# Windowed attention over 13 tiles: seven rounds in place of eight, and 21 idle products

**Profile.** How to read it: one execution, slowest core, us unless ns; L and a number is a source line. 1 busy time by engine, 2 the same in 40 slices (tenths; PEclk the granted TensorE clock), 3 DMA queues, 4 the chain that set the end, 5 groups by cost and what they waited for, 6 DMA issues and landing times.

```text
span 121.2 us, 3999 instructions; the slowest of 8 cores (119.8 to 121.2 us)
## 1 busy us (share of the span) xinstructions
PE 105.7 (87%) x1698; PEld 97.9 (81%) x1698; DVE 75.7 (62%) x164; ACT 58.2 (48%) x109; POOL 62.1 (51%) x70
## 2 busy tenths in 40 slices
PE   0013598999999999999999999999999999999990
PEld 0012696899989999888898889999999999887890
DVE  1057759488128940399165936982995699787542
ACT  4036799399651963347773533871741440320200
POOL 7849981400004890089349952990695289162000
PEclk9999999999999999999999999999999999999999
DMA  3999999950001000000000000000000000400464
GB/s 64 224 264 307 331 307 324 335 213 8 0 3 42 12 0 0 5 0 5 0 5 3 5 0 5 0 5 0 5 0 5 5 0 5 197 5 0 195 251 154
DMA packets 3617, 9.98 MB, mean 82 GB/s; under 512 B 560, under 2 KB 1552, under 8 KB 3600
## 3 DMA queue, kind: packets, MB, share of 16 engines
q1 hardware_dynamic: 3600, 9.74, 25.2%
HBM read 7.18 MB, written 2.41 MB: 79 GB/s over the span
## 4 chain that ended last, share of the span: by engine, by line
PE 80%; DMA 10%; DVE 3%; SPq 2%; issue 1%; POOL 0%; ACT 0%; DVEq 0%; ACTq 0%
PE acc L388 32%; PE acc L383 17%; PE acc L385 16%; DMA x_all<-in_x 10%; PE s_bank L402 6%; PE o_bank L421 6%; PE o_bank L340 2%; SPq L307 2%; DVE raw L634 1%; PE acc L370 1%; DVE k_pair L661 1%; POOL rstd L792 0%; DVE mv L638 0%; ACT w_hi L541 0%; DVE x_all L607 0%
## 5 line engine op out<-in xcount | busy, mean ns | idle before, releaser
L740 POOL TENSOR_TENSOR probs<-probs,peak 128x384 f32<-128x384 f32 (+1 forms) x13 | 10.8, 834 | 34.0 <-DVE peak L574 34.0
L747 POOL TENSOR_TENSOR p_pair<-probs,inv_pair 128x768 f32<-128x768 f32 (+1 forms) x13 | 19.3, 1484 | 2.2 <-DVE inv_pair L583 0.9
L572 DVE TENSOR_TENSOR probs<-s_bank,mask 128x384 f32<-128x384 f32 (+1 forms) x13 | 7.2, 551 | 17.8 <-PE s_bank L402 17.8
L388 PE MATMUL acc<-x_hi,w_hi 128*128 128x386 f32 (+3 forms) x72 | 17.1, 344 | 0.3 <-ACT w_hi L541 0.3
L388 PE MATMUL acc<-x_lo,w_hi 128*128 128x386 f32 (+3 forms) x72 | 16.9, 343 | 0.0
L388 PE MATMUL acc<-x_hi,w_lo 128*128 128x386 f32 (+3 forms) x72 | 16.8, 341 | 0.0
L497 ACT ACTIVATE k_pair<-acc,k_bias,parity 128x384 f32<-128x384 f32 (+2 forms) x24 | 14.6, 672 | 2.8 <-PE acc L388 2.5
L388 PEld LDWEIGHTS acc<-x_hi,w_hi 128*128 128x128 f32 x72 | 12.6, 189 | 1.2 <-issue 0.4
L756 POOL TENSOR_TENSOR x_all<-x_all,v_bias 128x384 f32<-128x384 f32 (+1 forms) x13 | 13.2, 1016 | 0.3 <-DMA v_bias<-v_bias 0.3
L388 PEld LDWEIGHTS acc<-x_hi,w_lo 128*128 128x128 f32 x72 | 12.6, 189 | 0.8
L388 PEld LDWEIGHTS acc<-x_lo,w_hi 128*128 128x128 f32 x72 | 12.6, 189 | 0.8
(11 more groups left out here) (89 smaller groups left out, 197.2 us busy)
## 6 DMA issues: line engine op xcount, KB each, us to landing
w_raw<-in_w SPq DMA_DIRECT2D x4, 576.0 KB, 14.1
x_all<-in_x SPq DMA_DIRECT2D x2, 576.0 KB, 6.9
out<-x_all SPq DMA_DIRECT2D x2, 576.0 KB, 3.1
x_all<-in_x SPq DMA_DIRECT2D x2, 512.0 KB, 11.7
x_all<-in_x SPq DMA_DIRECT2D x1, 768.0 KB, 9.7
x_all<-in_x SPq DMA_DIRECT2D x3, 256.0 KB, 12.2
out<-x_all SPq DMA_DIRECT2D x1, 768.0 KB, 3.4
x_all<-in_x SPq DMA_DIRECT2D x1, 432.0 KB, 10.7
```

The costliest lines, as they stand in the source:

```text
L388: mm = pe.matmul(dst, ws[wi][:, KINDS.index(kind), k, e * P:(e + 1) * P], xs[xi][:, k, last - n:last], **flags)
L740: pool.tensor_tensor(p, p, peak[0:n, t % 2, :].unsqueeze(2).to_broadcast([n, H, T]), ALU.subtract).then_inc(shifted, 1)
L747: pool.tensor_tensor(p_pair[t % 2][0:n], probs[t % 2][0:n].unsqueeze(2).to_broadcast([n, H, PAIR, T]), inv_pair[0:n, t % 2].unsqueeze(3).t ...
```

**Old kernel.**

| what | value |
| --- | --- |
| time, median of 3 runs | 122.71 us (122.52 to 133.08) |
| the profiled execution's own time | 122.94 us |
| its span on the slowest core | 121.2 us |
| TensorE matmuls busy | 105.7 us, 87% |
| VectorE busy | 75.7 us, 62% |
| GpSimd busy | 62.1 us, 51% |
| ScalarE busy | 58.2 us, 48% |
| TensorE's share of the chain that ended last | 80% |

**Task.**

```python
x = x + _L0_conv_ref(_gn(x), w_qkv, w_proj, b_proj)     # x: (4, 32, 98, 384)

def _gn(v, G=32, eps=1e-05):
    g = v.reshape(B_, H_, W_, G, C_ // G)
    m = jnp.mean(g, axis=(1, 2, 4), keepdims=True)
    s = jnp.var(g, axis=(1, 2, 4), keepdims=True)
    return ((g - m) / jnp.sqrt(s + eps)).reshape(v.shape)
...
    qkv = (x @ w_qkv.T).reshape(B, T, N, 3, H, hd)       # H = 12, hd = 32, T = 32, N = 98
    qkv = jnp.transpose(qkv, (3, 0, 4, 2, 1, 5))
    q, k, v = (qkv[0], qkv[1], qkv[2])
    attn = jnp.einsum('bhnqd,bhnkd->bhnqk', q, k) * scale
    attn = jnp.where(causal_mask, -jnp.inf, attn)
    attn = _softmax(attn, axis=-1)
    out = jnp.einsum('bhnqk,bhnkd->bhnqd', attn, v)
    return out @ w_proj.T + b_proj
```

**Patch.** The tile of 32 tokens moves from the end to the third place (`ODD`), into the first block; the first round scores three tiles, each later one a pair, and every tile is attended in the round after its scores. That makes seven rounds. The odd tile's scores lie in the output banks, and it has buffers of its own, in part where weights lay. Between two `normalise_p`, v's bias no longer stands. Behind the product of the reference point come 21 idle products of 32 x 2.

```diff
-BLOCKS = [3, 3, 4, 3]
-BLOCK_N = [3 * P, 3 * P, 4 * P, 2 * P + T]
+ODD = 2
+WIDTHS = [[P, P, T, P], [P] * 3, [P] * 4, [P] * 2]
+BLOCK_N = [sum(widths) for widths in WIDTHS]
...
-PROLOGUE = kq(0) + [("v", LAST, 0)]
-GROUPS = TILES // 2 + 2
-SCORES = [[t for t in (2 * g, 2 * g + 1) if t < TILES] for g in range(GROUPS)]
-ATTENDS = [[t for t in (2 * g - 3, 2 * g - 2) if 0 <= t < TILES] for g in range(GROUPS)]
-FILLS = [[("v", 0, 0)] + kq(1) + [("v", 1, 0)],
-         [("v", 2, 0)] + kq(2)[:3] + [("v", 3, 0)],
-         [("v", 4, 0)] + kq(2)[3:] + [("v", 5, 0)],
-         [("v", 6, 0)] + kq(3)[:3] + [("y", 0, 0), ("v", 7, 0)],
-         [("v", 8, 0)] + kq(3)[3:] + [("y", 0, 1), ("v", 9, 0)],
-         [("v", 10, 0), ("y", 0, 2), ("y", 1, 0), ("y", 1, 1), ("v", 11, 0)],
-         [("y", 1, 2), ("y", 2, 0), ("y", 2, 1)],
+PROLOGUE = kq(0) + [("v", ODD, 0)]
+PAIRS = [[0, 1, ODD]] + [[t, t + 1] for t in range(ODD + 1, TILES, 2)]
+GROUPS = len(PAIRS) + 1
+FILLERS = 21
+SCORES = PAIRS + [[]]
+ATTENDS = [[]] + PAIRS
+FILLS = [[("v", 0, 0), ("v", 1, 0)] + kq(1),
+         [("v", 3, 0), ("v", 4, 0)] + kq(2)[:3],
+         [("v", 5, 0), ("v", 6, 0)] + kq(2)[3:] + [("y", 0, 0)],
+         [("v", 7, 0), ("v", 8, 0)] + kq(3)[:3] + [("y", 0, 1)],
+         [("v", 9, 0), ("v", 10, 0)] + kq(3)[3:] + [("y", 0, 2)],
+         [("v", 11, 0), ("v", 12, 0)] + [("y", 1, e) for e in range(KC)] + [("y", 2, 0), ("y", 2, 1)],
          [("y", 2, 2)] + [("y", 3, e) for e in range(KC)]]
...
+def slot_of(t):
+
+    return t if t <= ODD else (t - ODD - 1) % 2
+
+def freed_by(t):
+
+    return max([s + 1 for s in range(t) if slot_of(s) == slot_of(t)], default=0)
...
+            banks, at = (o_bank, 0) if t == ODD else (s_bank, slot_of(t) * KC * HALF)
...
+            for _ in range(FILLERS):
+                pe.matmul(acc[0][0:T, 0:2], idle[:, 0:T], idle[:, 0:2], start=True, stop=True)
             keep_awake(2, P)
...
             for g in range(GROUPS):
-                first, second = (SCORES[g][n:n + 1] for n in range(2))
                 adds = [unit for unit in FILLS[g] if unit[0] == "y"]
-                for t in first + second:
+                for t in SCORES[g]:
                     mask_and_peak(t)
                 for t in ATTENDS[g]:
                     split_lo(t)
-                for t in first:
+                for t in SCORES[g]:
                     sum_and_invert(t)
-                if 0 < g < GROUPS - 1:
-                    turn_p(2 * g - 1)
-                for t in second:
-                    sum_and_invert(t)
-                for t in first:
+                for t in SCORES[g]:
                     turn_p(t)
...
                 if g == 0:
                     pool.wait_ge(v_bias_spread, 16 * (QUADS - 1))
-                    bias_v(LAST)
-                if g > 0:
-                    bias_v(2 * g - 1)
-                for t in SCORES[g][:1]:
+                    bias_v(ODD)
+                bias_v(SCORES[g][0])
+                for t in SCORES[g]:
                     normalise_p(t)
-                if g < GROUPS - 2:
-                    bias_v(2 * g)
-                for t in SCORES[g][1:]:
-                    normalise_p(t)
+                bias_v(SCORES[g][1])
```

More of the change, by code:

```diff
@@ L35 @@
 FULL = OWN // QUADS
-BLOCKS = [3, 3, 4, 3]
-NB = len(BLOCKS)
-TILES = sum(BLOCKS)
-BLOCK_N = [3 * P, 3 * P, 4 * P, 2 * P + T]
-BLOCK_END = [3, 6, 10, TILES]
+ODD = 2
+WIDTHS = [[P, P, T, P], [P] * 3, [P] * 4, [P] * 2]
+NB = len(WIDTHS)
+BLOCK_N = [sum(widths) for widths in WIDTHS]
+BLOCK_END = [sum(len(widths) for widths in WIDTHS[:b + 1]) for b in range(NB)]
+TILES = BLOCK_END[-1]
 BLOCK_MAX = max(BLOCK_N)
 assert FULL * QUADS + 1 == OWN and TILES == FULL + 1 and sum(BLOCK_N) == OWN_TOKENS
-TILE = [(b, j * P, min(P, BLOCK_N[b] - j * P)) for b in range(NB) for j in range(BLOCKS[b])]
-LAST = TILES - 1
+TILE = [(b, sum(WIDTHS[b][:j]), WIDTHS[b][j]) for b in range(NB) for j in range(len(WIDTHS[b]))]
 PIECE_W = [KC * n for n in BLOCK_N] + [1024, 1024, 512, 512, 512, 480, 368, 272]
@@ L101 @@
 Y_ORDER = [u for u in ORDER if u[0] == "y"]
-KEPT_ORDER = [u for u in ORDER if u[0] != "y" and u != ("v", LAST, 0)]
+KEPT_ORDER = [u for u in ORDER if u[0] != "y" and u != ("v", ODD, 0)]
+BIASED_ORDER = [ODD] + [t for t in range(TILES) if t != ODD]
 LAST_HALF = BLOCK_N[-1] // 2
@@ L135, in added_count, with group_of, tiles_through @@
     return Y_ORDER.index(unit) + 1
+def group_of(t):
+    return next(g for g in range(GROUPS) if t in SCORES[g])
+def tiles_through(lists, g):
+    return sum(len(tiles) for tiles in lists[:g + 1])
+def slot_of(t):
+    return t if t <= ODD else (t - ODD - 1) % 2
+def freed_by(t):
+    return max([s + 1 for s in range(t) if slot_of(s) == slot_of(t)], default=0)
 def windowed_norm_attention_kernel(nc, x, w, b_proj, out):
@@ L158, in windowed_norm_attention_kernel @@
         qT = [spare[:, KC * BLOCK_MAX * i:KC * BLOCK_MAX * (i + 1)].rearrange("p (k n) -> p k n", k=KC) for i in range(2)]
-        v = [spare[:, 2 * KC * BLOCK_MAX + C * i:2 * KC * BLOCK_MAX + C * (i + 1)] for i in range(4)]
+        v = [spare[:, 2 * KC * BLOCK_MAX + C * i:2 * KC * BLOCK_MAX + C * (i + 1)] for i in range(3)]
         k_pair = [sb(f"k_pair{i}", [P, KC, BLOCK_MAX // T, PAIR, T]) for i in range(2)]
@@ L166, in windowed_norm_attention_kernel @@
         oT = [[sb(f"oT_{s}{i}", [P, KC, max(BLOCK_N[i::OTS])], F32R) for s in ("hi", "lo")] for i in range(OTS)]
[L167 to L170, removed]
+        old_w = w_raw[0:T, 0:3, :, :].rearrange("p w k c -> p (w k c)")
+        probs.append(old_w[:, 0:H * T].rearrange("p (h k) -> p h k", h=H))
+        p_pair.append(old_w[:, H * T:3 * H * T].rearrange("p (h s t) -> p h s t", h=H, s=PAIR))
+        pT_pair.append(old_w[:, 3 * H * T:5 * H * T].rearrange("p (h s t) -> p h s t", h=H, s=PAIR))
+        peak = sb("peak", [P, 3, H])
+        total = sb("total", [P, 3, H])
+        inv_total = sb("inv_total", [P, 3, H])
+        inv_pair = sb("inv_pair", [P, 3, H, PAIR])
         mask = sb("mask", [P, PAIR, T])
@@ L185, in windowed_norm_attention_kernel @@
         below_ref = sb("below_ref", [P, 1])
-        moments = sb("moments", [P, 1 + SUMS_WIDE])
+        moments = p_pair[1][:, :, :, :].rearrange("p h s t -> p (h s t)")[:, 0:1 + SUMS_WIDE]
         sums = sb("sums", [P, len(SUMMED), SUMS_WIDE])
@@ L211, in v_of @@
         def v_of(t):
-            return v[3 if t == LAST else t % 3]
+            return v[slot_of(t)]
         x_loaded = [sem(f"x_loaded{i}") for i in range(PIECES)]
@@ L297, in o_parts, with s_parts @@
         def o_parts(t):
-            n, at = TILE[t][2], t % 2 * KC * HALF
-            return o_bank[:, 0:max(1, n // HALF), at:at + KC * HALF].rearrange("p r (c n) -> p r c n", c=KC)[:, :, :, 0:min(n, HALF)]
+            n, at = TILE[t][2], slot_of(t) * KC * HALF
+            wide = min(n, HALF)
+            return o_bank[:, 0:max(1, n // HALF), at:at + KC * wide].rearrange("p r (c n) -> p r c n", c=KC)
+        def s_parts(t):
+            banks, at = (o_bank, 0) if t == ODD else (s_bank, slot_of(t) * KC * HALF)
+            return banks[:, :, at:at + KC * HALF].rearrange("p r (c m) -> p c r m", c=KC)
         block = ctx.enter_context(nc.Block())
@@ L349, in product @@
                         pe.wait_ge(y_added, added_count(before))
-                    elif before == ("v", LAST, 0):
+                    elif before == ("v", ODD, 0):
                         pe.wait_ge(tail_added, 2)
@@ L363, in product @@
                     pe.wait_ge(mean_split, 1)
-                if unit == ("v", LAST, 0):
+                if unit == ("v", ODD, 0):
                     pe.wait_ge(tail_step, 4)
@@ L395, in score @@
                 pe.wait_ge(kept, kept_count(("q", b, KC - 1)))
-                wait(pe, masked, t // 2 * 2)
+                wait(pe, masked, tiles_through(SCORES, group_of(t) - 1))
                 for c in range(KC):
@@ L400, in score @@
                             at = slice(HALF * r, HALF * r + HALF)
-                            to = t % 2 * KC * HALF + c * HALF
-                            mm = pe.matmul(s_bank[T * q:T * q + T, r, to:to + HALF],
+                            mm = pe.matmul(s_parts(t)[T * q:T * q + T, c, r, :],
                                            qT[b % 2][at, c, first + T * q:first + T * q + T],
@@ L411, in attend @@
                 pe.wait_ge(p_ready, t + 1)
-                pe.wait_ge(v_biased, (t + 1) % TILES + 1)
-                wait(pe, o_split, (t - 1) // 2 * 2 + 1)
+                pe.wait_ge(v_biased, BIASED_ORDER.index(t) + 1)
+                if group_of(t) == 0:
+                    pe.wait_ge(masked, ODD + 1)
+                else:
+                    pe.wait_ge(o_split, tiles_through(ATTENDS, group_of(t)))
                 for c in range(KC):
@@ L419, in attend @@
                             at, wide = slice(HALF * r, HALF * r + min(n, HALF)), min(n, HALF)
-                            to = t % 2 * KC * HALF + c * HALF
```

(60 more changed lines are left out.)

**Forecast.** The prediction took TensorE to bound the kernel, busy 9 tenths or more in nearly every slice from the first product on. One round of switching fewer gave 122.7 - 0.3 = 122.4 us, range 121.8 to 123.1.

**Outcome.** Change in run time: +0.69%.

The changed kernel took 123.88 us in the median, the kernel before 122.93 us; the ratio is 1.0069 with a 95% interval of 1.0049 to 1.0088. Medians are over all executions, while ratios leave out those in which a die ran longer at a lower granted clock, as happened to either kernel (133.08 us before, 132.62 us after). The prediction was 122.4 us: a gain of 0.3 us was forecast, and a loss of about 0.85 us came (0.0069 of 122.93).

What follows compares the result with a forecast made beforehand.

Steps and rivals of the forecast that it cites:

- One round of switching fewer is worth 0.3 us: TensorE switching between wide products and small matmuls: about 0.20 us a round beyond its matmuls, perhaps 0.1 us more inside.
- The longer softmax chain has 1.2 us of slack, so no wait: Second tile of a pair: its transpose would end at 93.57 us, the attends start at 94.76, so no wait.
- The 21 idle products cost nothing, since they fall where TensorE waits for statistics: On TensorE during its wait for statistics: 21 products at an estimated 64 to 100 ns each, adding nothing.
- The blocks have the same sum of tokens: Blocks of 416, 384, 512, 256 tokens replace 384, 384, 512, 288: no product removed, all 13 tiles keep their matmuls.
- The strongest way to the other side: Softmax chain of VectorE, ScalarE and GpSimd misses its slack by about 1 us in the two shortest rounds: 124.4 us.

**Why the prediction was wrong.**

The prediction forecast a gain of 0.3 us and saw none of the losses; a loss of about 0.85 us came. In what follows the tail is the time from VectorE's first half of the last addition to the end, a fetch is a DMA packet of 16 KB of TensorE's program, on the trace's queue "instruction", and a burst is the scores and attends of a pair of tiles.

- *One round of switching fewer is worth 0.3 us.* Borne out: from the first product to the last addition 93.88 us in place of 94.27, 0.39 us less, and a round keeps its price (0.63 us from the first product behind the attends to the next, as before). That all of the 0.39 us is the round saved is argued; no run sets it apart.
- *The longer softmax chain has 1.2 us of slack, so no wait.* Right: the second tile's transpose ends at 96.80 us and the attends start at 98.43, 1.6 us of slack, and TensorE shows no wait behind the first product.
- *The 21 idle products cost nothing, since they fall where TensorE waits for statistics.* This is the step that failed. Their own 2.4 us (114 ns each, where 64 to 100 ns were estimated without a row) are indeed hidden, as TensorE on the slowest core waits another 1.35 us for statistics behind them, but the prediction counted their time and not their instructions. They add 84 recorded TensorE instructions (3591 in all, 3507 without them), and the stream then needs a 14th fetch of 16 KB, which keeps one DMA engine busy for 0.9 us at 116.4 us, when the last stores begin. At the end about one engine in sixteen works on for 0.5 us after the others. **This is the main cause of the measured outcome**: the tail from the last addition to the end grew from 2.90 to 3.43 us, and with nothing moved but that fetch, by 30 instructions of fulfilled waits behind the last scores, the tail was 2.84 us and the kernel took 123.23 us in place of 123.88, a ratio of 1.0023 in place of 1.0069. The shorter last block, 256 tokens in place of 288, stood in that run too, so it is not the cause.
- *The blocks have the same sum of tokens* (the prediction put nothing down for the new cut). This step failed too. The first product started 0.42 us later, which takes back the gain. It starts 7.94 us behind VectorE's statistics of the last piece of the load in both kernels, and these began at 15.80 us in place of 15.38, though as many bytes lie ahead of that piece. It is not the idle products: without them the first product started at 23.89 us (23.32 before, 23.74 in the changed kernel), and in the kernel before with them at 23.63. What the blocks change is that the first is 416 tokens in place of 384, so 48 KB more come ahead of the third block, 0.16 us by the 310 GB/s of the page's slices (an estimate). With 192 KB of the fourth block fetched ahead of the third in the kernel before, the first product started at 24.00 us and the time rose to 123.50 us, so the order of the loads can cost as much. That it is the cause of the 0.42 us is argued, and why the last piece lands later stays open.
- *The strongest way to the other side is a softmax chain that misses its slack.* It did not happen; the way to the other side lay in the program's own size and in the later start.

Nor was the part of the idle products understood. Without them the changed kernel took 127.84 us, with 12 more 128.83 us, and the kernel before with the same 21 took 133.78 us. In each of these TensorE stood still inside bursts or right behind them, waiting for nothing that the profile shows, up to 2.3 us at a time, and fetches start inside those bursts; in the kernel before and in the changed one no fetch starts in the first 1.8 us of a burst, and nothing stands still. With 12 more, and in the kernel before with the 21, the granted clock also fell to 0.50 behind a pause, on four and on six of the eight cores. The idle products place the fetches for seven rounds; at the end their 14th fetch costs about 0.6 us of what that gains.

The Trainium skill (Runtime: NRT & Kernel Launch, Instruction fetch mechanics) says that an engine's program is streamed in blocks of 16 KiB, 256 instructions, and that crossing a block is "mostly hidden". The traces agree on the size (16 KB packets, and 3327 recorded instructions between the first and the last of 14 fetches in the changed kernel, 256 for each on average). On the cost they agree for most fetches and differ for two kinds: those that start well inside a burst of 384 instructions in 2.2 us, most of them followed by pauses of 0.5 to 2.3 us, and the one that meets the last stores, 0.5 us.

**What to carry to other kernels.**

When a change adds or removes instructions on an engine with bursts of small matmuls, work out where its instruction fetches fall before and after: read the packets of the instruction queue in the trace, and look for "issue" in the engine's waits. Instructions without work were not free here even in idle time, as they moved every later fetch; so time a new schedule with the fetches placed for it too. At the end of a kernel keep the last fetch away from the last stores; 30 instructions of fulfilled waits behind the last scores did it here, for 0.6 us. Keep such waits few: in the kernel before, 84 instructions of them among the products cost 2.6 us from the first product to the last addition.

**What was not expected of the hardware.**

- A program of the same arithmetic and order runs 8% longer with 21 idle products of 57 ns per matmul (2.40 us for 42) put in an idle stretch near its start: 133.78 us against 122.92. The trace has pauses of 6.0 to 7.6 us on a core, and a granted clock of 0.50 behind a pause on six of eight cores.
- One fetch of 16 KB delays the last stores by 0.5 us although about one engine in sixteen is late: the wait for the stores takes 1.7 to 1.9 us in place of 1.3 to 1.4. In the changed kernel it did so on all eight cores, where it started 2.1 to 2.3 us ahead of the last addition. In the kernel before with the idle products it cost 0.2 us on two cores and 0.7 us on two others with a start 2.2 to 2.8 us ahead, and in no run did it cost anything with a start 3.4 us or more ahead.
